# Four layers on eight cores: a third matrix's rounding on GpSimd, wider gelu and gating, norms on ScalarE

## The chip, the cores and the metric

The kernel runs on all eight cores of one Trainium2 chip. Each core works on its own four sequences of 64 tokens (two tiles of 128 tokens) and nothing is exchanged between cores. The metric is the device time of the slowest core, in microseconds; what is given for a kernel is the median of its runs.

## The reference

x has the shape (32, 64, 256), float32. Four layers are applied in turn, each added to x:

```
x = x + attention(layernorm(x), ctx)          # a: 32 heads of 8, 8 groups, causal, softmax, w_o, b_o
x = x + bit_ffn(layernorm(x))                 # b
x = x + wkv(layernorm(x), ctx)                # c: weighted sums over the earlier tokens, per channel
x = x + fp8_ffn(layernorm(x))                 # d
```

Layer b quantises its activations to integers in -128..127 by the row's largest magnitude, and its three weight matrices (256 x 1024 or 1024 x 256) to -1, 0, 1: with s = 1 / mean(|w|), w becomes clip(round(w s), -1, 1) / s. It computes silu(q(x) Wg) * (q(x) Wu), an RMS norm with a weight, a second quantisation and the product with Wd. Layer c computes, for keys k (the norm of x) and values v (ctx), y = sum(exp(decayed k) v) / sum(exp(decayed k)), with an extra weight u on the current token. Layer d casts activations and weights to fp8 and computes (gelu(x W0) * (x W1)) Wl. Each layernorm is (x - mean) / sqrt(var + 1e-5) over the 256 columns.

## The kernel before

Each engine has its own list of instructions in a fixed order, written out by hand at the end of its block: GpSimd in lines 338 to 381, TensorE in 653 to 760, ScalarE in 896 to 969, VectorE in 1223 to 1387. An instruction is issued when all before it on its engine are, and when its semaphore has the value that its `_wait_ge` names. So the order within an engine, and the semaphores between engines, set what runs when. t is the tile (0 or 1), and the two tiles are worked on in turn, with one being ahead. SyncE's queue loads x, the context, the weights of a, then raw8 (weights of layer d, float32) and raw (weights of layer b) matrix by matrix; it stores each tile at the end, once d_x4 says that its last sum is done.

The weights of b are made ternary on the chip, w being the matrix (0 gate, 1 up, 2 down) and h a half of 1024 columns. `w_add_columns` (L826, ScalarE) sums magnitudes, `w_add_rows` (L567, TensorE) adds over the partitions, `w_mean` (L1061 to 1063, VectorE) makes wsc (the mean), winv (its inverse) and wsq (wsc / 127). `w_round` (L833, ScalarE) adds the constant 12582912 to w * winv, which rounds it; `w_signs` (L837, ScalarE) takes that constant off and the sign. The weights of d are brought to fp8 values: `w_clip` (L1070, VectorE) gives the part within 128, `w_beyond` (L844, ScalarE) and `w_at_least_one` (L1075, VectorE) the factor for what lies beyond, `w_join` (L317, GpSimd) multiplies them, in 24 pieces of 256 columns.

Stage a: `a_centre`, `a_turn_x`, `a_queries`, `a_keys_values`, then scores twice (by query for the row maxima, `a_maxima`, L1027, and by key for `a_exp`, L818), in four chunks a tile; `a_low` (L1041) splits the exponentials, `a_weigh_values` sums the values, `a_turn_heads`, `a_take_heads` (L822), `a_output` (L556) and `a_sum` (L1057) end the layer. `a_bias` (L293, GpSimd) has added b_o to x before.

Each norm runs `statistics` (L983), `mean_and_variance` (L986) and `variance` (L989) on VectorE, `root` (L288, a power of -0.5 of one column) on GpSimd, and for c and d `normalise` (L992) on VectorE. In b the mean is taken off by `b_centre` (L1078, VectorE), and the root goes into the scales, which are one-column operations: `b_scale` (L1085), `b_scales` (L1089, 1090), `b_inverse_scale`, `b_factor`, then `b_integers` (L1111) writes int16 that `b_turn` turns and `b_take` (L847, ScalarE) copies out. `b_up` (L587) gives gate and up products in banks of 512 columns, `b_silu` (L852, ScalarE) and `b_gated` (L1115, VectorE) multiply them, `b_squares` (L860) sums the squares; `b_rms_scale` (L1102) and `b_mean_square` (L1096, 1099) on VectorE and `b_rms` (L326, 327) on GpSimd make the RMS factor. `b_weigh` multiplies by the weight, half of it on GpSimd (L322) and half on VectorE (L1121); `b_largest` (L1125), `b_largest_scaled`, `b_hidden_scale`, `b_hidden_inverse`, `b_hidden_factor` and `b_hidden_integers` (L1144) quantise again, `b_turn_hidden`, `b_take_hidden` (L863), `b_down` (L604) and `b_sum` (L1148) end the layer.

Stage c: `c_turn`, `c_key` (L1154), `c_enter` and `c_take_now` (exponentials on ScalarE), running sums as scans (L1162, L1172), `c_inverse` (L1184), `c_quotient` (L1192), `c_turn_back` and `c_sum` (L1196). `keeps` (L307, GpSimd) scales the decays that the scans use, `rates` (L297 to 301) makes what c needs of w and u. Stage d: `d_turn`, `d_take` (L887), `d_up` (L640) in four parts of a tile, each with 256 columns of both products in one bank, `d_gelu` (L890, ScalarE) and `d_gated` (L1199, VectorE) on 256 columns each, four steps that round to fp8 values (`d_powers`, `d_constants`, `d_put_on`, `d_take_off`, L1208 to L1218) in parts of six and two of the eight chunks, `d_down` (L650), `d_out` and `d_sum`.

Between the steps TensorE multiplies zeros (L390, `clock_start`, `clock_heads` and so on) so that it isn't idle; nothing reads these products.

## Time and profile before

| | us |
|---|---|
| runs (three), median | 89.44 to 90.56, 90.32 |
| the profiled execution, its time | 90.37 |
| its span on core 4, the slowest | 88.8 |
| spans of all cores | 86.4 to 88.8 |
| busy in the span: TensorE | 62.2 (70%) |
| VectorE | 66.9 (75%) |
| ScalarE | 53.2 (60%) |
| GpSimd | 37.5 (42%) |

The profile shows one execution on its slowest core. Times in it count from the span's start, and the execution's own time is longer than the span by what lies around it. A matmul's end is modelled, and the zero products are part of TensorE's busy time. Records of neighbouring instructions on an engine overlap by some tenths of a microsecond, so the distance from start to start tells what one costs its engine. "idle before" is time in which the engine waited, with the instruction that released it.

### The profile page before, as it was taken

How to read it: one execution, taken by the hardware profiler on the slowest of the kernel's cores; microseconds unless marked ns; L12 is line 12 of the kernel's file. 1: busy time of each engine (PE TensorE's matmuls, PEld its weight loads, DVE VectorE, ACT ScalarE, POOL GpSimd, SP SyncE). 2: the span in 40 equal slices, each digit the busy share in tenths (PEclk: the TensorE clock that was granted, in tenths of full speed). 3: DMA queues.
4: the chain of work that ended last, by engine and by line, in shares of the span. 5: the costliest groups of instructions: out<-in, count | busy, mean ns of one | idle time of the engine just before them, and what ended most of it. 6: DMA issues, size and time to landing. Idle time of an engine off the chain costs nothing.

```text
span 88.8 us, 1631 instructions; the slowest of 8 cores (86.4 to 88.8 us)
## 1 busy us (share of the span) xinstructions
PE 62.2 (70%) x496; PEld 34.9 (39%) x496; DVE 66.9 (75%) x182; ACT 53.2 (60%) x94; POOL 37.5 (42%) x66
## 2 busy tenths in 40 slices
PE   2269199995888754997986797919801599839940
PEld 0034178542446443554332243404400333728530
DVE  0122323399999959879889999979879999699960
ACT  0621135869969999999998998916200400956030
POOL 6520002000000089999776999970540049620000
PEclk9999999999999995559999999996597557999998
DMA  0989999999999840000000000000000000000002
GB/s 1 172 221 185 267 280 339 332 347 338 297 336 332 334 166 17 0 0 0 0 0 11 0 0 0 0 0 0 0 0 0 4 0 0 7 0 0 0 28 90
DMA packets 2746, 9.12 MB, mean 103 GB/s; under 512 B 433, under 2 KB 1330, under 8 KB 1970
## 3 DMA queue, kind: packets, MB, share of 16 engines
q1 hardware_dynamic: 2304, 8.82, 32.2%
q10 hardware_dynamic: 434, 0.20, 0.9%
q8 instruction: 4, 0.07, 0.3%
q14 instruction: 4, 0.03, 0.1%
HBM read 8.75 MB, written 0.26 MB: 101 GB/s over the span
## 4 chain that ended last, share of the span: by engine, by line
POOL 24%; DVE 24%; PE 18%; issue 13%; DMA 9%; ACT 7%; SPq 2%; POOLq 0%; DVEq 0%
POOL w L317 12%; DMA wkv<-in_w_kv 9%; PE bank L390 4%; ACT soft L818 3%; DVE soft L1199 3%; DVE late L1184 2%; PE bank L428 2%; POOL keep L307 2%; PE bank L604 2%; POOL b_hw L322 2%; POOL c_rs L288 2%; POOL bs L326 2%; PE bank L465 2%; DVE soft L1041 1%; POOL wless L297 1%
## 5 line engine op out<-in xcount | busy, mean ns | idle before, releaser
L390 PE MATMUL bank<-zeros 128*128 128x512 bf16 x76 | 25.9, 467 | 2.6 <-POOL half L271 1.8
L317 POOL TENSOR_TENSOR w<-w_near,w_ratio 128x256 bf16<-128x256 fp8e4 x24 | 16.7, 716 | 17.5 <-DVE w_near L1070 17.5
L390 PEld LDWEIGHTS bank<-zeros 128*128 128x128 bf16 x76 | 8.4, 115 | 10.5 <-issue 6.6
L833 ACT ACTIVATE raw<-raw,winv 128x1024 f32<-128x1024 f32 x6 | 6.9, 1176 | 0.0
L1041 DVE TENSOR_TENSOR soft<-soft 128x512 f16<-128x512 f32 x8 | 5.7, 746 | 1.4 <-ACT soft L818 1.3
L844 ACT ACTIVATE w_ratio<-raw 128x1024 fp8e4<-128x1024 f32 x6 | 6.5, 1087 | 0.0
L837 ACT ACTIVATE tern<-raw 128x1024 bf16<-128x1024 f32 x6 | 6.5, 1079 | 0.0
L826 ACT ACTIVATE tern<-raw 128x2048 bf16<-128x2048 f32 x3 | 5.8, 1928 | 0.0
L818 ACT ACTIVATE soft<-bank,pad_col 128x512 f32<-128x512 f32 x8 | 5.2, 702 | 0.9 <-PE bank L526 0.9
L1027 DVE TENSOR_REDUCE nmx<-bank 128x8 f32<-128x512 f32 x8 | 5.2, 680 | 0.5 <-PE bank L498 0.5
L334 POOL TENSOR_TENSOR late<-late,ctxT 128x256 f32<-128x256 f32 x2 | 1.8, 886 | 8.1 <-DVE late L1177 8.1
L288 POOL TENSOR_TENSOR a_rs<-a_ve,half 128x1 f32<-128x1 f32 x2 | 1.1, 569 | 9.1 <-DVE a_ve L989 9.1
L556 PE MATMUL bank<-tail,att 128*128 128x256 f32 x8 | 3.2, 539 | 2.2 <-ACT att L822 2.2
L587 PE MATMUL bank<-tern,b_qT 128*128 128x512 bf16 x16 | 3.9, 378 | 1.1 <-ACT b_qT L847 1.1
L872 ACT ACTIVATE c_in<-c_k 128x256 f32<-128x256 f32 x2 | 0.8, 410 | 6.3 <-DVE c_k L1154 6.3
L887 ACT ACTIVATE d_xT<-bank 128x256 fp8e4<-128x256 f32 x2 | 0.8, 383 | 6.2 <-PE bank L623 6.2
L640 PE MATMUL bank<-d_xT,w 128*128 128x128 fp8e4 x64 | 3.9, 219 | 0.7 <-ACT d_xT L887 0.7
L999 DVE TENSOR_TENSOR k<-bank,k 128x64 bf16<-128x64 f32 x2 | 0.4, 224 | 5.2 <-ACT k L781 5.2
L609 PE MATMUL bank<-cf,b_c 128*128 128x128 f32 x4 | 0.9, 302 | 4.8 <-DVE b_c L992 4.8
L1075 DVE TENSOR_SCALAR w_ratio<-w_ratio 128x1024 fp8e4<-128x1024 fp8e4 x6 | 4.2, 706 | 0.0
L1070 DVE TENSOR_SCALAR w_near<-raw 128x1024 fp8e4<-128x1024 f32 x6 | 4.1, 682 | 0.0
L640 PEld LDWEIGHTS bank<-d_xT,w 128*128 128x128 bf16 x64 | 3.6, 98 | 1.0 <-issue 0.9
(154 smaller groups left out, 159.1 us busy)
## 6 DMA issues: line engine op xcount, KB each, us to landing
...
```

Source lines behind the costliest of these rows:

```text
L317: G.tensor_tensor(w8[:, w, part], w_near[:, w, part], w_ratio[:, w, part], ALU.mult)._wait_ge(E["w_top"], 2 * w + h // 4 + 1).then_inc(E[" ...
L390: mm(bank[at][:], zeros[:, 0:P], zeros[:], start=True, stop=True)
L640: last = mm(bk[:, (2 * a + h) * P:(2 * a + h + 1) * P], wg8[:, a, i, (2 * j + h) * P:(2 * j + h + 1) * P], d_xT[:, t, i, :], start=(i == 0 ...
L818: A.activation(probs[:, t, c, :], score_bank(TILES * G4 + n)[:], ACT.Exp, bias=pad_col[:, t:t + 1], scale=SCALE)._wait_ge(E["a_st"], n + 1 ...
L826: A.activation(tern[:, w, :], raw[:, w, :], ACT.Abs, accum_out=asum[:, w:w + 1])._wait_ge(E[loaded], 16).then_inc(E["w_abs"], 1)
L833: A.activation(w_half(w_rnd, w, h), w_half(raw, w, h), ACT.Identity, bias=ROUND, scale=winv[:, w:w + 1])._wait_ge(E["w_inv"], w + 1).then_ ...
L837: A.activation(w_half(tern, w, h), w_half(w_rnd, w, h), ACT.Sign, bias=-ROUND)._wait_ge(E["w_rnd"], 2 * w + h + 1).then_inc(E["w_tern"], 1)
L844: A.activation(w_ratio[:, w, part], raw8[:, w, part], ACT.Abs, scale=1.0 / E4_TOP, saturate=False).then_inc(E["w_far"], 1)
L1027: V.tensor_reduce(nmx[:, t, c * 8:(c + 1) * 8], score_bank(i)[:].rearrange("p (r m) -> p r m", m=S), X, ALU.max, negate=True)._wait_ge(E[" ...
L1041: V.tensor_tensor(p_low[:, t, c, :], probs[:, t, c, :], p_high[:, t, c, :], ALU.subtract)._wait_ge(E["a_exp"], t * G4 + c + 1).then_inc(E[ ...
L1070: V.tensor_scalar(w_near[:, w, part], raw8[:, w, part], -E4_TOP, E4_TOP, ALU.max, ALU.min, saturate=False).then_inc(E["w_clip"], 1)
L1075: V.tensor_scalar(w_ratio[:, w, part], w_ratio[:, w, part], 1.0, None, ALU.max, saturate=False)._wait_ge(E["w_far"], 2 * w + h + 1).then_i ...
```

## The change

On GpSimd: `w_round_down` rounds matrix 2 in four parts of 512 columns (ScalarE's w_round(2,0) and w_round(2,1) go), and `b_scales`, `b_rms_scale` and `b_mean_square` move there from VectorE. `mean_off` is new: it writes the negative mean of c or d. wsq is gone; 1/127 is a constant of each user. On ScalarE: `b_centre` writes mean - x (b_factor has the opposite sign), and `normalise` for c and d is now two passes, `centre` (adds the negative mean) and `normalise` (multiplies by the root). In d, gate and up products have a bank each, `d_up` runs in two parts, and `d_gelu` and `d_gated` take 512 columns. The fp8 rounding takes tile 0 in one part of eight chunks and tile 1 in two of four. The order of all four lists changes.

```
-            w_round(2, 0)          # ScalarE's list, and w_round(2, 1) further on
+            def w_round_down(h):
+                part = slice(h * HC * D // 4, (h + 1) * HC * D // 4)
+                G.tensor_scalar(w_rnd[:, 2, part], raw[:, 2, part], winv[:, 2:3], ROUND, ALU.mult, ALU.add)._wait_ge(E["w_inv"], 3).then_inc(E["w_rnd2"], 1)
+            def mean_off(t, s):
+                G.tensor_scalar(ln_off[s][:, t:t + 1], ln_mv[s][:, t, 0:1], -1.0, None, ALU.mult)._wait_ge(E[f"{s}_aggr"], t + 1).then_inc(E[f"{s}_off"], 1)
+            def b_scales(t):
+                pool.wait_ge(E["w_scale"], 2)
+                G.tensor_scalar(bs[:, t, 4:5], wsc[:, 0:1], bs[:, t, 1:2], 1.0 / Q_MAX, ALU.mult, ALU.mult)._wait_ge(E["b_dq"], t + 1)
+                G.tensor_scalar(bs[:, t, 5:6], wsc[:, 1:2], bs[:, t, 1:2], 1.0 / Q_MAX, ALU.mult, ALU.mult).then_inc(E["b_cu"], 1)
+            def b_rms_scale(t):
+                G.tensor_scalar(bs[:, t, 17:18], bs[:, t, 5:6], bs[:, t, 5:6], 1.0 / HID, ALU.mult, ALU.mult)._wait_ge(E["b_cu"], t + 1).then_inc(E["b_c2"], 1)
+            def b_mean_square(t, j):      # as before, on GpSimd
...
```

GpSimd's list, up to the root of d, is now:

```
root(0,a) root(1,a) w_join(0,0) w_join(0,1) w_join(0,2) rates w_round_down(0) w_round_down(1) w_round_down(2)
w_join(0,3) a_bias(0) w_join(0,4) a_bias(1) w_join(0,5) root(0,b) w_join(0,6) b_scales(0) root(1,b) b_rms_scale(0)
w_join(0,7) w_round_down(3) w_join(1,0) w_join(1,1) b_scales(1) b_weigh(0) b_mean_square(0,0) b_mean_square(0,1)
w_join(1,2) w_join(1,3) b_rms(0) b_weigh(1) b_down_scale(0) b_rms_scale(1) b_mean_square(1,0) b_mean_square(1,1)
b_rms(1) w_join(1,4) w_join(1,5) b_down_scale(1) mean_off(0,c) root(0,c) keeps w_join(1,6) w_join(1,7)
mean_off(1,c) root(1,c) c_values_now(0) c_values_now(1) mean_off(0,d) root(0,d) w_join(2,0..3) mean_off(1,d) root(1,d) w_join(2,4..7)
```

```
+            def b_centre(t):                # ScalarE
+                A.activation(b_c[:, t, :], x_all[:, t, :], ACT.Identity, bias=ln_mv["b"][:, t, 0:1], scale=-1.0)._wait_ge(E["b_aggr"], t + 1).then_inc(E["b_cen"], 1)
+            def centre(t, s, dst):
+                A.activation(dst[:, t, :], x_all[:, t, :], ACT.Identity, bias=ln_off[s][:, t:t + 1])._wait_ge(E[f"{s}_off"], t + 1).then_inc(E[f"{s}_cen"], 1)
+            def normalise(t, s, dst):
+                act.wait_ge(E[f"{s}_cen"], t + 1)
+                A.activation(dst[:, t, :], dst[:, t, :], ACT.Identity, scale=ln_rs[s][:, t:t + 1])._wait_ge(E[f"{s}_rstd"], t + 1).then_inc(E[f"{s}_xh"], 1)
```

ScalarE's list between the first exponential and stage d:

```
a_exp(0,0) a_exp(0,1) w_round(0,0) a_exp(0,2) a_exp(0,3) w_add_columns(2) a_exp(1,0..3) w_beyond(1,0) w_round(0,1) w_round(1,0) w_round(1,1)
a_take_heads(0) w_signs(0,0) w_signs(0,1) w_signs(1,0) a_take_heads(1) b_centre(0) w_signs(1,1) w_beyond(1,1) w_beyond(2,0) b_centre(1)
b_take(0) b_silu(0,0) b_silu(0,1) b_take(1) b_squares(0,0) b_silu(1,0) b_squares(0,1) b_silu(1,1) w_signs(2,0) w_signs(2,1) b_squares(1,0) b_squares(1,1)
b_take_hidden(0,0) b_take_hidden(0,1) w_keep centre(0,c) normalise(0,c) b_take_hidden(1,0) b_take_hidden(1,1) c_enter(0) c_take_now(0)
centre(1,c) normalise(1,c) w_beyond(2,1) c_enter(1) c_take_now(1) centre(0,d) normalise(0,d)
```

VectorE's list loses the moved operations. Within it, w_at_least_one(0,0) and (0,1) leave the row maxima of stage a, w_clip(0,0) enters them, b_scale(0) follows a_sum(1), b_sum(1) stands right behind c_key(0), and w_at_least_one(2,1) and w_clip(2,1) stand right ahead of the first d_gated. On TensorE, a_output(0) follows the last a_weigh_values of tile 1, and c_turn(0) stands ahead of b_down(1):

```
             variance(1, "d")
+            w_at_least_one(2, 1)
+            w_clip(2, 1)
             d_gated(0, 0)
```

## Rows read from the trace of the kernel before

**Rows 1.** Spans of the cores: span, mean granted TensorE clock.

```profile
core 4: 88.8 us, clock 0.900
```

**Rows 2.** Core 4 by stage: length; busy per engine (instructions); clock; DMA share, GB/s.

```profile
0.00:25.26 25.26, 17.79 (x140) 10.19 (x141) 11.62 (x33) 12.52 (x26) 3.81 (x17) 1.00 0.88 257
25.26:44.17 18.91, 14.82 (x168) 9.08 (x167) 16.27 (x48) 18.91 (x25) 12.21 (x19) 0.82 0.35 123
44.17:57.15 12.98, 10.36 (x56) 4.56 (x55) 12.49 (x34) 12.38 (x23) 11.47 (x15) 1.00 0.01 2
57.15:64.27 7.12, 4.79 (x25) 2.44 (x23) 6.17 (x17) 2.77 (x6) 3.37 (x7) 0.76 0.00 0
64.27:75.86 11.59, 6.16 (x19) 2.45 (x19) 10.98 (x23) 1.31 (x4) 5.02 (x8) 0.71 0.00 1
75.86:88.80 12.94, 8.29 (x92) 6.19 (x92) 9.39 (x31) 5.32 (x13) 1.58 (x3) 0.97 0.07 22
```

**Rows 3.** The chain that ended last: start, length, what.

```profile
36.76 0.44 POOL grow L301
...
62.37 1.88 PE bank L604 x8
...
64.27 0.49 DVE x_all L1148
```

**Rows 4.** ScalarE in order of time: start, length, line, operation, idle before.

```profile
25.26 2.42 ACT L818 ACTIVATE soft<-bank,pad_col 128x512 f32<-128x512 f32 x4 [0.89 <-PE bank L526]
...
43.13 1.19 ACT L833 ACTIVATE raw<-raw,winv 128x1024 f32<-128x1024 f32 x1
44.17 0.41 ACT L847 CAST b_qT<-bank 128x256 bf16<-128x256 int16 x1
44.60 1.28 ACT L852 ACT_TABLE_LOAD   x1
...
48.30 0.69 ACT L852 ACTIVATE soft<-bank,bs 128x512 f32<-128x512 f32 x1 [0.24 <-PE bank L587]
```

**Rows 5.** TensorE in order of time: the output products of stage a.

```profile
34.64 2.07 PE L556 MATMUL bank<-tail,att 128*128 128x256 f32 x4 [1.56 <-ACT att L822]
...
41.44 1.13 PE L556 MATMUL bank<-tail,att 128*128 128x256 f32 x4 [0.63 <-ACT att L822]
```

**Rows 6.** VectorE in order of time, stages b and c.

```profile
59.28 0.41 DVE L992 TENSOR_SCALAR b_c<-x_all,c_mv,c_rs 128x256 f32<-128x256 f32 x1 [0.44 <-POOL c_rs L288]
59.60 0.48 DVE L1144 TENSOR_SCALAR b_hq<-b_hw,bs 128x512 int16<-128x512 f32 x1
...
68.59 0.36 DVE L1154 TENSOR_TENSOR c_k<-bank,grow 128x256 f32<-128x256 f32 x1
...
69.32 0.42 DVE L1192 TENSOR_TENSOR c_y<-late 128x256 f32<-128x256 f32 x1
...
74.94 0.86 DVE L1192 TENSOR_TENSOR c_y<-late 128x256 f32<-128x256 f32 x1
```

**Rows 7.** Groups by line and shape: count, busy us, mean ns, idle before.

```profile
L317 POOL TENSOR_TENSOR w<-w_near,w_ratio 128x256 bf16<-128x256 fp8e4 x24 | 16.7, 716 | 17.5 <-DVE w_near L1070 17.5
...
L270 POOL MEMSET zeros<- 128x512 bf16 x1 | 0.5, 524 | 0.4 <-POOLq L1391 0.4
...
L1089 DVE TENSOR_SCALAR bs<-wsq,bs 128x1 f32<-128x1 f32 x2 | 0.4, 200 | 0.0
```

**Rows 8.** Single lines of GpSimd: ns min/median/max, first and last start.

```profile
L317 POOL TENSOR_TENSOR w<-w_near,w_ratio x24: 631/639/1153, 31.4 to 76.3; 128x256 bf16<-128x256 fp8e4 x24
L322 POOL TENSOR_TENSOR b_hw<-b_h,lnw x2: 1268/1460/1652, 47.4 to 50.6; 128x512 f32<-128x512 f32 x2
L307 POOL TENSOR_SCALAR keep<-keep,wkeep x2: 1024/1075/1126, 53.7 to 54.7; 128x128 f32<-128x128 f32 x2
L298 POOL TENSOR_SCALAR wmore<-tail x1: 624/624/624, 34.5 to 34.5; 128x2 f32<-128x2 f32 x1
L327 POOL TENSOR_TENSOR bs<-bs x2: 189/189/189, 52.9 to 57.2; 128x1 f32<-128x1 f32 x2
```

391 lines of the change are left out of this document (186 added, 205 removed).

## The prediction

> **What bounds the kernel now.** I read first the spans of the cores [rows 1]: the page shows core 4, the slowest, 88.8 us. Then the busy time by stage [rows 2], cut at five marks: the first exponential (25.26 us), the copy of the turned integers of stage b, tile 0 (44.17), the statistics of c, tile 0 (57.15), the residual sum of b, tile 1 (64.27), the turn back of c, tile 1 (75.86). Between 25.26 and 44.17 ScalarE is busy for 18.91 of 18.91 us, VectorE for 16.27. From 44.17 on VectorE sets the pace: 12.49 of 12.98, 6.17 of 7.12, 10.98 of 11.59 us, and 9.39 of the last 12.94, of which some 2 us are the output transfer. So: ScalarE up to 44 us, VectorE after it. The chain of waits says much the same, but it runs through GpSimd in the middle; where it crosses to tile 1 it goes from the root for c through b's product (8 matmuls, 1.88 us) to the residual sum at 64.27 [rows 3].
>
> The kernel's own time in this execution is 90.37 us, 1.6 us above its span; it stands at the median of the runs (90.32), so a gain counted in the trace is taken off 90.37.
>
> **Start, to the first exponential.** No work is removed; the order changes. Tile 1's centring, turn, keys and values come before tile 0's queries are turned, and ScalarE takes both absolute passes over w_ratio behind the last key copy. ScalarE waited 0.89 us in front of the first exponential [rows 4]. In the new order its two passes of 1.9 us with column sums end at about 24.4, and the first scores by key are ready at 24.2 (the two half-passes that VectorE no longer makes there are 0.6 us each). Gain 0.9 us.
>
> **ScalarE, 25 to 44 us.** One rounding pass goes (1.19 us long, 1.04 from start to start [rows 4]), and two centrings of 256 columns come: 0.4 us each by the copy of the same size [rows 4], 0.7 as they follow each other. w_round(0,0) now stands ahead of the third exponential and waits some 0.3 us for the mean. ScalarE alone would reach b_take(0) at 44.17 - 0.9 - 1.04 + 0.7 + 0.3 = 43.2. But the data comes later: a_take_heads(0), which ran ahead of exp(1,3), now runs behind it and four weight passes (36.6 in my walk), its product takes from 1.1 (tile 1) to 2.1 us (tile 0) [rows 5], and b_scale(0) is now queued behind a_sum(1) on VectorE. This gives b_take(0) between 43.5 and 44.8. I take 43.8, a gain of 0.4, and keep both ends (+0.7 to -0.6).
>
> **VectorE, 44.17 to the quotient of c, tile 1 (end 75.8) [rows 6].** Gone: b_centre(1), 0.3; three of the four normalisations of c and d (one step takes 0.33, from 59.28 to 59.60 [rows 6]), 1.0; eight one-column operations (b_scales(1) 2, b_rms_scale 2, b_mean_square 4), 0.12 to 0.2 each by the row of 0.20 [rows 7] and the overlap of neighbours, 1.2 together. Moved behind the quotient: w_clip(2,1) and w_at_least_one(2,1), 0.6 each, 1.2. w_at_least_one(1,1) comes into the stretch and w_clip(1,1) leaves it: nothing. With the 0.4 of before: 0.4 + 0.3 + 1.0 + 1.2 + 1.2 = 4.1 us, if nothing new is waited for. The three subtractions of wsq go too, on no path.
>
> **What it adds on GpSimd.** Fourteen one-column scalar operations and four roundings of 512 columns. No row has either; bounds from the nearest [rows 7, 8]. One column: below, 0.19 (one-column product of two tensors); above, 0.62 (two columns, same kind of operation). I take 0.30, since the second 64-column scaling was done in 0.44 [rows 3], columns included. Rounding: below, 0.52 (512 columns filled, nothing read); above, 4.3 (four times the 1.075 us of 128 columns of keep). A product that reads two tensors of 512 columns has 1.27 in its quiet instance [rows 8]; one that reads one should lie between 0.52 and 1.27: 1.0. The keep rows are inflated, I think, as VectorE's 512-column passes ran at the same time. The Trainium skill (GPSIMD Engine Reference, Engine selection) says that one-input operations run at roughly line rate on GpSimd; by it the rounding would be an estimated 0.5 to 0.8 us and the sum the same, because it is hidden.
>
> Where they stand: three roundings wait for w_mean(2) (about 32.3 us), behind them a_bias(0), a_bias(1) and the root of b. At 1.0 each GpSimd reaches the root at 38.5 and waits there until 41.5: cover of some 2.7 us, up to 1.9 per rounding. Then b_scales(0) (covered by ScalarE's table load of 1.28 [rows 4]), root(1,b), the fourth rounding, three joins of 0.64 and b_scales(1), done at 47.7; ScalarE wants it at 47.7 for silu(1,0), which ran at 48.30 before [rows 4]: no loss. The means of squares, b_rms and b_weigh(1) end at 53.1, and VectorE wants b_weigh(1) at 53.8. b_rms(1) ends at 55.1 where VectorE wants it at 55.2. So at 0.30 GpSimd is just in time everywhere; this is the weak place. With it tile 1's second integers end at 58.0, not 60.08 [rows 6].
>
> **c and d's norms on ScalarE.** ScalarE was busy 2.77 of 7.12 and 1.31 of 11.59 us there [rows 2], so two passes of 0.4 cost nothing but latency: centring runs beside the root, scaling takes 0.45 where VectorE took 0.41. mean_off stands ahead of the root on GpSimd and delays it by 0.15; twice on the path (c and d of tile 1), 0.3. The residual b_sum(1) comes at 60.3 instead of 64.27, c_key(1) at 65 instead of 68.59 [rows 6], and VectorE is then the bound again.
>
> **Shared work time.** GpSimd gets 8.2 us more (4 x 1.0 + 14 x 0.3). VectorE's product of two SBUF tensors takes 0.42 us alone and 0.86 beside joins [rows 6]. That is rare: the joins have a mean of 0.716 [rows 7] against a median of 0.639 [rows 8], so about a tenth of GpSimd's time there is spent held up. I put half of a tenth of the 8.2 us on VectorE, 0.4; with what the walk loses at b_gated (0.3) the 4.1 becomes 3.4 at the quotient.
>
> **d.** The two moved half-passes come back right ahead of the first gating: +1.2. normalise(1,d) goes, 0.33; gating is 4 x 0.6 instead of 8 x 0.33: -0.24. By the sum d is 0.6 longer, and 0.1 of it lies in VectorE's idle time: +0.5. The last part of d_y is now half a tile instead of a quarter, four matmuls of 0.13 behind it instead of two; that is inside the 0.5. The table load of Gelu (1.28) ran in front of the first gelu; now it lies under c_turn_back(1).
>
> **Sum.** 3.4 - 0.5 - 0.3 = 2.6 us; 90.37 - 2.6 = 87.8.
>
> **Rivals.**
> (1) One-column operations on GpSimd cost 0.45 to 0.6. Ten of them lie in one row between b_scales(1) and b_rms(1); each 0.1 moves b_rms(1) by 1 us, and from 0.3 on nothing covers it. At 0.45 the gain falls by 1.7 (89.4), at 0.55 it is gone (90.5). For: no scalar operation on GpSimd has a row under 0.44. Against: all rows ran beside VectorE's wide passes. Chance 0.20.
> (2) GpSimd and VectorE hold each other up. From the 0.86 beside 0.42: if half of the 8.2 us doubles what VectorE does at the time, 3 us or more of the sum are lost: 90.4 to 91.2. Against: the joins' mean is only 12% above their median [rows 7, 8]. Chance 0.08. The Trainium skill (Perfetto Trace Analysis, Optimizing Scalar/DVE Operations) says that the two share an SBUF port, and moving work between them might not help; by that rule it would be this rival.
> (3) The other side: the roundings cost what keep's columns cost. At 4.3 us three of them end at 45.2, the joins and both a_bias lie behind, and the root of b comes at 48.5 instead of 41.9. The start of b and all behind it slips by 6.6: 94 us. It begins at 1.9 us each, eats the gain at 2.8 and makes it slower by 2% at 3.4. Against: the 64-column row of the same operation, 0.44. Chance 0.08.
> (4) Identity isn't in the loaded table of Gelu, and the norm of d, tile 1, costs two loads of 1.28 more: 90.3. For: no row has Identity behind Gelu. Against: it ran behind Exp and Silu with no load of its own, the four loads are accounted for by the functions. Chance 0.03.
> (5) All waits close and the first-order sum holds (4.1 and more): 86.2 or less. 0.03.
>
> **How the numbers follow.** Forecast, 86.3 to 88.5, 0.58. The forecast's own range comes from b's start (+-0.6), the one-column price (0.2 to 0.35) and the contention (0.2 to 1.0). The range 86.3 to 90.3 adds rivals 1 and 4 and leaves out rivals 3 and 5 and most of 2. 2% is 1.8 us, about what a measurement of this kernel can tell from no change: faster (below 88.5) is the forecast and rival 5, 0.61; within 2% are rivals 1, 2 and 4, 0.31; slower is rival 3, 0.08.
>
> **What would show it.** First exponential near 24.4. A rounding on GpSimd near 1.0 and one-column operations near 0.3 from start to start. GpSimd idle before the root of b. b_take(0) near 43.8; b_sum(1) between 60 and 61.5; c_key(1) near 65; the quotient of tile 1 ending at 72.4; first gating near 75; no table load behind the first gelu. The prediction is wrong if VectorE shows waits on GpSimd at b_hidden_scale or ScalarE at silu(1,0), or if a_bias is late for a_sum(0).

## The result, and the profile after

The changed kernel takes 91.58 us (median of four runs, 90.57 to 91.61), the kernel before 89.94 beside it (four runs, 89.44 to 90.56). The ratio is 1.0148, with a 95% interval of 1.0082 to 1.0215: 1.5% slower. Forecast were 87.8 us and a range that ends at 90.3. The time is outside the range, on the other side, and the sections below show which terms of the sum were off. Some executions of any kernel are in a slower state, in which the cores of one die show a lower clock: the ratios here are taken without them, the times and spans with them, and the profiled execution of the kernel before is one.

The profiled execution took 91.61 us. These are the spans of three of its cores.

```profile
core 0: 86.2 us, clock 0.921
core 1: 90.0 us, clock 0.848
...
core 7: 86.8 us, clock 0.912
```

Core 1 is the slowest, and the page shows it. The cores do the same work and differ by 3.8 us. They reach the first exponential after 21.6 to 24.0 us, and need 19.4 to 21.5 us from there to the take of b, tile 0. The second is shortest on cores 0 and 7, whose granted clock in that stretch was 0.82, and longest on core 1 with 0.60. The mean clock of the whole span doesn't rank the cores: in the kernel before, the fastest core (86.4 us) had 0.840. So a single slowest core is a poor witness for a term of half a microsecond. What follows is read on each of the eight cores, between eight events, and averaged; the next fence is core 1 cut at five of them (columns as in [rows 2]).

```profile
0.00:23.95 23.95, 18.02 (x140) 10.40 (x141) 10.37 (x31) 12.73 (x26) 3.81 (x17) 1.00 0.87 254
23.95:45.41 21.46, 18.65 (x169) 10.52 (x169) 17.34 (x44) 19.07 (x26) 16.90 (x22) 0.60 0.39 127
45.41:58.40 12.99, 9.41 (x51) 4.39 (x52) 12.17 (x24) 10.67 (x20) 12.13 (x23) 1.00 0.01 2
58.40:63.30 4.90, 3.18 (x23) 1.68 (x22) 2.59 (x10) 3.32 (x9) 4.90 (x10) 1.00 0.00 0
63.30:74.92 11.62, 7.13 (x24) 2.80 (x22) 11.31 (x25) 4.76 (x12) 5.52 (x10) 0.71 0.00 0
74.92:90.00 15.08, 9.89 (x92) 7.49 (x92) 10.31 (x24) 5.68 (x10) 5.22 (x8) 0.89 0.06 19
```

The cuts are the first exponential, the take of b (tile 0), the residual sum of b (tile 0), that of tile 1, the end of the quotient of c (tile 1). The third mark of [rows 2] is the norm's statistics, half a microsecond behind the residual sum of b. Three stretches stand out against [rows 2]. In the second, ScalarE is no longer busy throughout (19.07 of 21.46, before 18.91 of 18.91), and TensorE's granted clock is 0.60, before 0.82. In the third GpSimd is as busy as VectorE. The last is 2.1 us longer than the 12.94 of before, from nearly the same mark.

The means over the eight cores, of before, after and each run of the next section. T0 is b_take(0), S0 and S1 are the residual sums of b, K1 is c_key(1), Q1 the end of the quotient of c, tile 1, E the end of the last residual sum of d. All but the last three columns are of one profiled execution. "Span" is the mean span of all cores in all runs, less that of the kernel before in the same set of runs (86.8 to 87.0); it is steadier than a slowest core, and a difference of 0.3 us or less means little. Where no ratio is given, there were too few runs for one.

```
                       first exp  ->T0   ->S0   ->S1   ->K1   ->Q1   ->E    span   time   ratio (95%)
before                   24.10   19.17  12.40   7.62   4.32   7.21  10.86    -    89.94
after                    22.89   20.40  12.98   5.26   4.18   7.45  13.16  +1.4   91.58  1.015 (1.008-1.022)
a1_passes_back           22.65   20.70  12.96   5.58   4.20   7.46  12.09  +0.4   90.51  1.013 (1.001-1.025)
a2_norm_behind_gelu      22.80   20.24  13.04   5.23   4.19   7.45  12.77  +0.8   91.24  1.018 (1.006-1.030)
a3_heads_early           22.41   20.52  12.98   4.98   4.21   7.47  13.19  +1.3   93.07
a4_all_three             22.63   20.13  12.99   5.19   4.23   7.47  11.74  -0.2   90.41
a5_tile0_first           22.03   19.70  13.98   4.90   4.21   7.47  13.20  +1.3   90.63  1.005 (1.000-1.010)
b1_wide_alone            24.23   18.94  12.39   7.57   4.32   7.21  11.30  +0.3   90.42  1.004 (1.000-1.007)
b2_norms_alone           23.47   20.19  12.37   8.19   3.96   6.71  11.70  +1.5   91.22  1.016 (1.011-1.020)
b3_scales_alone          24.03   19.03  13.59   8.48   4.31   7.21  11.15  +2.3   92.21  1.025 (1.018-1.032)
b4_round_alone           23.45   19.16  14.63   7.09   4.31   7.21  10.95  +1.9   91.76  1.023 (1.017-1.030)
c1_scales_back           22.47   20.35  15.34   4.51   4.21   7.48  13.18  +3.0   93.03  1.031 (1.023-1.040)
c2_a1_a2_a5              22.91   19.81  14.17   5.24   4.20   7.45  11.77  +0.2   89.82  1.002 (0.991-1.012)
c3_and_scales_back       22.30   19.53  16.34   4.67   4.36   7.45  11.68  +1.7   91.30  1.015 (1.005-1.024)
d1_start_alone           22.40   19.73  12.37   7.51   4.32   7.21  10.93  -0.3   89.32  0.996 (0.992-1.000)
d2_d_norms_on_vector     22.56   19.61  14.23   5.39   4.23   8.01  11.77  +0.9   90.78
d3_narrow_too            22.48   19.81  13.97   5.31   4.18   8.01  11.96  +1.1   90.77  1.012 (1.005-1.018)
d4_rounding_back         22.45   22.70  12.75   5.26   4.19   7.45  13.14  +2.7   92.93  1.034 (1.027-1.041)
d5_joins_ahead           22.25   19.54  14.52   5.21   4.29   8.12  10.95  +0.3   90.34
d6_heads_too             22.63   19.48  14.17   5.12   4.25   8.13  10.90  -0.4   90.33
```

Read the second line against the first. The start gains 1.2 us. The way to T0 loses 1.2. From T0 to Q1, 31.55 has become 29.87, a gain of 1.7. Stage d loses 2.3. Together +0.6 in the two profiled executions, and +1.4 over all runs; the execution of before that was profiled has a mean span of 87.8 against 87.0 over its runs, so the first of the two sums flatters the change. The start also varies most from one execution to the next: the kernels whose start is that of the kernel before (the first line and b1 to b4) lie at 23.45 to 24.23, all with the new order at 22.03 to 22.91.

Tile 0's way to b_take(0), on core 1. First ScalarE (columns as in [rows 4]).

```profile
23.95 1.26 ACT L856 ACTIVATE soft<-bank,pad_col 128x512 f32<-128x512 f32 x2 [0.25 <-PE bank L568]
...
35.55 0.40 ACT L860 COPY att<-bank 128x256 f32<-128x256 f32 x1
35.81 2.99 ACT L875 ACTIVATE tern<-raw 128x1024 bf16<-128x1024 f32 x3
39.73 0.37 ACT L860 COPY att<-bank 128x256 f32<-128x256 f32 x1 [0.94 <-PE bank L590]
40.44 0.51 ACT L886 ACTIVATE b_c<-x_all,b_mv 128x256 f32<-128x256 f32 x1 [0.33 <-DVE b_mv L1040]
...
44.28 0.51 ACT L886 ACTIVATE b_c<-x_all,b_mv 128x256 f32<-128x256 f32 x1 [0.49 <-DVE b_mv L1040]
45.41 0.37 ACT L897 CAST b_qT<-bank 128x256 bf16<-128x256 int16 x1 [0.62 <-PE bank L613]
```

TensorE, same core.

```profile
36.89 0.47 PE L582 MATMUL bank<-vbd,soft 128*128 128x18 bf16 x12 [0.89 <-DVE soft L1091]
37.22 2.05 PE L598 MATMUL bank<-tail,att 128*128 128x256 f32 x4
...
41.20 1.91 PE L598 MATMUL bank<-tail,att 128*128 128x256 f32 x4
```

And VectorE.

```profile
39.31 0.42 DVE L1107 TENSOR_TENSOR x_all<-x_all,bank 128x256 f32<-128x256 f32 x1 [1.03 <-PE bank L598]
...
43.15 0.42 DVE L1107 TENSOR_TENSOR x_all<-x_all,bank 128x256 f32<-128x256 f32 x1 [1.69 <-PE bank L598]
...
43.95 0.20 DVE L1131 TENSOR_SCALAR bs<-bs,b_rs 128x1 f32<-128x1 f32 x1
```

ScalarE has the heads of tile 0 at 35.55, but the product that needs them starts at 37.22, because a_weigh_values(1,3) stands ahead of it and waits for a_low(1,3), which VectorE makes behind two half-passes. The product takes 2.05 us at the low clock, so a_sum(0) runs at 39.31. Then tile 0 waits for tile 1: b_scale(0) (43.95) is queued behind a_sum(1) (43.15), in front of which VectorE stands idle for 1.69 us. ScalarE's waits in these lines are 2.63 us. That is core 1. The stretch from the exponential to T0 depends on the clock: in the kernel before it took 18.9 us on the five cores with 0.82 there and 19.4 to 19.9 on the three with 0.61 to 0.65; now it takes 19.44 on the two with 0.82 and 20.1 to 21.5 on the six with 0.60 to 0.68. So 0.5 us of the loss stands at the same clock, and the rest comes with the low clock, which now holds on more cores and costs each more.

The new work of GpSimd on the same core.

```profile
32.42 4.80 POOL L320 TENSOR_SCALAR raw<-raw,winv 128x512 f32<-128x512 f32 x3
...
41.54 0.57 POOL L288 TENSOR_TENSOR b_rs<-b_ve,half 128x1 f32<-128x1 f32 x1 [1.14 <-DVE b_ve L1043]
...
44.24 0.27 POOL L344 TENSOR_SCALAR bs<-wsc,bs 128x1 f32<-128x1 f32 x1 [1.53 <-DVE bs L1131]
44.48 0.27 POOL L345 TENSOR_SCALAR bs<-wsc,bs 128x1 f32<-128x1 f32 x1
...
46.34 0.69 POOL L320 TENSOR_SCALAR raw<-raw,winv 128x512 f32<-128x512 f32 x1
...
76.64 1.34 POOL L292 TENSOR_SCALAR d_off<-d_mv 128x1 f32<-128x1 f32 x1 [0.62 <-DVE d_mv L1040]
```

Three roundings beside VectorE's passes take 1.6 us each, the one alone 0.69. A one-column operation costs 0.24 from start to start. But a negation of one column, 0.29 to 0.51 us in its three other places, takes 1.34 us while VectorE makes w_at_least_one(2,1) and w_clip(2,1).

The same thing from VectorE's side: its groups by shape, between T0 and S1.

```profile
L1124 DVE TENSOR_SCALAR w_ratio<-w_ratio 128x1024 fp8e4<-128x1024 fp8e4 x2 | 2.8, 1381 | 0.0
...
L1162 DVE TENSOR_SCALAR bs<-bs 128x1 f32<-128x1 f32 x2 | 0.4, 214 | 0.5 <-POOL bs L335 0.4
```

The same group in the kernel before, core 4, in the same stage:

```profile
L1075 DVE TENSOR_SCALAR w_ratio<-w_ratio 128x1024 fp8e4<-128x1024 fp8e4 x2 | 1.4, 682 | 0.0
```

Two half-passes of w_at_least_one take 1381 ns in the mean (1.12 and 1.64 us) instead of 682. That is 1.4 us more work on the engine that sets the pace; how much of it moved the end is asked below.

The stretch from T0 to S1 in the changed kernel, VectorE on core 1, shows where it ends up waiting.

```profile
58.20 0.21 DVE L1162 TENSOR_SCALAR bs<-bs 128x1 f32<-128x1 f32 x1 [0.36 <-POOL bs L335]
58.40 0.48 DVE L1177 SCALAR_TENSOR_TENSOR x_all<-bank,bs,x_all 128x256 f32<-128x256 f32 x1
...
62.16 0.42 DVE L1183 TENSOR_TENSOR c_k<-bank,grow 128x256 f32<-128x256 f32 x1 [1.57 <-PE bank L651]
63.30 0.48 DVE L1177 SCALAR_TENSOR_TENSOR x_all<-bank,bs,x_all 128x256 f32<-128x256 f32 x1 [0.71 <-PE bank L646]
```

S0 (58.40) now stands behind b_largest_scaled(1) and b_hidden_scale(1), which wait for GpSimd; in the kernel before it stood ahead of both. That alone puts the mark some 0.9 us later (from tile 1's b_largest to S0 it takes 2.0 us instead of 1.1), so the growth of the way to S0 is one of order. Marks that kept their place are tile 1's second b_largest, 10.96 us behind T0 in the mean where it was 11.27, and the end of tile 1's last b_hidden_integers, 15.17 where it was 15.90. Behind it VectorE waits 1.57 us for the product that c_key(0) reads and 0.7 to 1.5 us for b's product of tile 1.

Last, the page's lines of the slices (40 of 2.25 us): TensorE's busy tenths and its granted clock.

```profile
PE   2669499978859989699766695856621999459960
...
PEclk9999999999985555555999999999995559995899
```

The clock is at the lower of its two levels (1.2 GHz instead of 2.4) from the 13th to the 19th slice, 27 to 43 us. It fell within the 12th slice, in which TensorE was busy for 5 tenths; in the two ahead of that it was busy for 8.

### The profile page after: what moved, and what is told of

Read it like the earlier page. It is cut to its first block, busy times and chain, and to the rows that moved or that the text cites. A ratio compares the mean times of both kernels' runs of the same rounds, so it can differ in the third digit from the quotient of the medians.

```text
span 90.0 us, 1632 instructions; the slowest of 8 cores (86.2 to 90.0 us)
## 1 busy us (share of the span) xinstructions
PE 66.3 (74%) x496; PEld 37.3 (41%) x496; DVE 64.1 (71%) x155; ACT 56.2 (62%) x98; POOL 48.5 (54%) x84
## 4 chain that ended last, share of the span: by engine, by line
DVE 26%; PE 25%; POOL 18%; issue 9%; ACT 8%; DMA 8%; SPq 2%; POOLq 1%; DVEq 0%; ACTq 0%
DMA wkv<-in_w_kv 8%; POOL w L326 6%; PE bank L432 6%; PE bank L598 4%; PE bank L682 4%; DVE late L1213 4%; ACT soft L856 3%; DVE soft L1091 3%; POOL b_hw L331 3%; DVE nmx L1077 3%; PE bank L470 2%; PE bank L692 2%; ACT tern L864 2%; DVE w_near L1119 2%; DVE w_ratio L1124 2%
## 5 line engine op out<-in xcount | busy, mean ns | idle before, releaser
L326 POOL TENSOR_TENSOR w<-w_near,w_ratio 128x256 bf16<-128x256 fp8e4 x24 | 18.4, 785 | 16.3 <-DVE w_ratio L1124 16.3
L1124 DVE TENSOR_SCALAR w_ratio<-w_ratio 128x1024 fp8e4<-128x1024 fp8e4 x6 | 5.9, 990 | 0.0
L682 PE MATMUL bank<-d_xT,w 128*128 128x128 fp8e4 x64 | 5.1, 255 | 0.7 <-POOL w L326 0.7
L320 POOL TENSOR_SCALAR raw<-raw,winv 128x512 f32<-128x512 f32 x4 | 5.5, 1381 | 0.0
L682 PEld LDWEIGHTS bank<-d_xT,w 128*128 128x128 bf16 x64 | 4.8, 117 | 0.9 <-issue 0.9
L582 PEld LDWEIGHTS bank<-vbd,soft 128*128 128x128 bf16 (+1 forms) x96 | 3.3, 107 | 3.0 <-issue 3.0
L871 ACT ACTIVATE raw<-raw,winv 128x1024 f32<-128x1024 f32 x4 | 4.4, 1168 | 0.0
L563 PE MATMUL bank<-cb 128*128 128x256 bf16 x16 | 3.5, 339 | 1.3 <-DVE cb L1083 1.2
L842 ACT ACTIVATE q<-bank,a_rs 128x256 bf16<-128x256 f32 x4 | 1.7, 470 | 4.2 <-PE bank L497 4.2
L582 PE MATMUL bank<-vbd,soft 128*128 128x18 bf16 x96 | 3.4, 176 | 0.9 <-DVE soft L1091 0.9
```

What stands on the lines that cost most here:

```text
L326: G.tensor_tensor(w8[:, w, part], w_near[:, w, part], w_ratio[:, w, part], ALU.mult)._wait_ge(E["w_top"], 2 * w + h // 4 + 1).then_inc(E[" ...
L582: last = mm(bank[3 + t][:, j * 18:(j + 1) * 18], part[:, t, c, here], vbd[:, t, v, g, :, :].rearrange("p b d -> p (b d)"), start=(part is ...
L682: last = mm(bk[:, h * P:(h + 1) * P], wg8[:, a, i, (4 * j + h) * P:(4 * j + h + 1) * P], d_xT[:, t, i, :], start=(i == 0), stop=(i == DC - 1))
L1124: V.tensor_scalar(w_ratio[:, w, part], w_ratio[:, w, part], 1.0, None, ALU.max, saturate=False)._wait_ge(E["w_far"], 2 * w + h + 1).then_i ...
```

## The experiments

The a and c kernels edit the changed kernel, the b kernels make one part of the change alone in the kernel before; of the d kernels the first edits the kernel before, the others the changed one.

**The moved half-passes, ahead of c_key(0) again.**

```
+            w_clip(2, 1)              # VectorE, ahead of c_key(0); gone ahead of d_gated(0, 0)
+            w_at_least_one(2, 1)
+            w_beyond(2, 1)            # ScalarE, behind b_take_hidden(0, 1)
```

> The changed kernel with w_clip(2,1) and w_at_least_one(2,1) moved from ahead of the first d_gated to ahead of c_key(0), where VectorE waited 1.6 us, and w_beyond(2,1) ahead of w_keep on ScalarE. From the end of tile 1's quotient to the last sum, every core took 10.86 us before and 13.0 to 13.3 us after. Theory A (order): the two half-passes cost twice there, 1.2 us themselves and by holding GpSimd's mean_off(1,d) and root; that stretch falls to 11.3 to 11.9 us and the kernel by 1.2 to 1.7. Theory B (width): 512-column gelu and gating are the loss; the stretch stays above 12.5 and the kernel gains under 0.6 us.

Stage d 12.09 instead of 13.16, the way to S1 +0.3. The span falls by 1.1 us. The passes cost on the path nearly what the prediction priced (1.2), and the hole that they were moved out of had covered all but 0.3 of them.

**The norm of d, tile 1, behind the second gelu.**

```
             d_gelu(0, 1)
+            centre(1, "d", d_x)       # were ahead of d_gelu(0, 1)
+            normalise(1, "d", d_x)
```

> The changed kernel with centre(1,d) and normalise(1,d) behind d_gelu(0,1) on ScalarE, not ahead of it. VectorE waited 1.10 us for d_gelu(0,1). Theory A (order): that wait goes, the stretch from the quotient to the last sum falls by 0.6 to 1.1 us (to about 12.1), and the kernel with it. Theory B (width): the second gating comes sooner, but tile 1's d_up and its wide gelu set the end; under 0.3 us.

Stage d 12.77, so 0.4 of its length was this, less than the first theory's 0.6 to 1.1. In the changed kernel VectorE waits for the second gelu, which stands behind both passes of the norm on ScalarE.

```profile
77.86 0.68 DVE L1229 TENSOR_TENSOR soft<-bank,soft 128x512 bf16<-128x512 f32 x1
79.64 0.69 DVE L1229 TENSOR_TENSOR soft<-bank,soft 128x512 bf16<-128x512 f32 x1 [1.10 <-ACT soft L940]
```

**Tile 0's heads early.** a_output(0) ahead of the last a_weigh_values of tile 1, a_take_heads(0) ahead of w_round(1,0), both a_bias ahead of the roundings, a_sum(0) ahead of w_at_least_one(1,0), w_clip(1,0) behind a_low(1,3).

> The changed kernel with tile 0's heads early: a_take_heads(0) ahead of w_round(1,0), a_turn_heads(0) and a_output(0) ahead of the fillers and of the last a_weigh_values, both a_bias ahead of the roundings on GpSimd, a_sum(0) and its statistics ahead of w_at_least_one(1,0), a_low(1,3) ahead of w_clip(1,0). Theory A: from the first exponential to b_take(0), 19.4 to 21.5 us after against 18.9 to 19.9 before, falls to 18.5 to 19.5 on the cores with a low clock, and the kernel by 0.8 to 1.5 us. Theory B: ScalarE's own work sets b_take(0); the gain is under 0.4 us.

The way to T0 isn't shorter (20.52 against 20.40). On core 4 a_sum(0) now ran at 34.76, but b_centre(0) stood behind a_take_heads(1) and b_scale(0) behind a_sum(1), as in the changed kernel. The four runs spread from 91.24 to 93.42 us, so the time of 93.07 says little.

```profile
38.54 0.37 ACT L860 COPY att<-bank 128x256 f32<-128x256 f32 x1 [1.24 <-PE bank L590]
38.81 0.51 ACT L886 ACTIVATE b_c<-x_all,b_mv 128x256 f32<-128x256 f32 x1
```

**The three together.**

> The three reorderings together. Theory A: the gains add, 2.5 to 4 us off the changed kernel, 87.5 to 89, faster than the kernel before. Theory B: under 1.2 us, 90.3 or more.

Stage d 11.74: the two gains in d add (1.42). Two of its runs took 88.92 and 89.02 us, the other two 91.80 and 92.12, so the median says little, and the span ties with before. The two short ones are some 0.8 us below the kernel before; more runs of this kernel might show a small gain, and nothing here rules it out.

**Tile 0's scales ahead of tile 1's sum.**

```
             a_sum(0) ... b_largest_of_x(0)
+            b_scale(0) b_inverse_scale(0) b_factor(0) b_integers(0)     # were behind a_sum(1)
             a_sum(1)
```

with b_take(0) ahead of b_centre(1) on ScalarE, b_turn(0) ahead of two zero products on TensorE.

> The changed kernel with b of tile 0 freed from tile 1: variance(0,b) ahead of w_clip(1,1), b_scale(0) to b_integers(0) ahead of a_sum(1) on VectorE, b_take(0) ahead of b_centre(1) on ScalarE, and two of the fillers (four products of zeros) between a_output(1) and b_up(0,0) left out, one moved behind b_turn(0). Heads early (the third reordering) changed nothing: 20.5 us from the first exponential to b_take(0), 20.4 after. Theory A (tile 0 queued behind a_sum(1), which is late when TensorE's clock is low): the stretch falls by 1.0 to 1.6 us, to 19 to 19.4, and mean spans by as much. Theory B (ScalarE's own passes): it falls by at most 0.6, ScalarE being free at b_take(0) for 0.6 us after.

T0 comes 0.7 earlier behind the exponential (1.0 to 1.6 was the theory), and the way to S0 is 1.0 longer: nothing is left. VectorE waits 1.1 us further on for silu(1,0). So b_take(0) alone isn't what the end of b, tile 0, hangs on. One more thing is in this trace: the second half-pass takes 0.68 us here on all cores, not 1.64, and S0 isn't sooner for that either.

**Each part alone in the kernel before.** b1: D_BANKS, D_PARTS, d_up, d_gelu, d_gated and the rounding parts of the change. b2: b_centre, centre, normalise on ScalarE, mean_off on GpSimd. b3: b_scales, b_rms_scale, b_mean_square on GpSimd. b4: w_round_down in four places between GpSimd's joins.

> The kernel before with one part of the change: gate and up products in banks of their own, gelu and gating on 512 columns, the fp8 rounding in parts of 8, 4 and 4 chunks. Every core took 10.86 us from the quotient of tile 1 to the last sum; with the three reorderings the changed kernel still takes 11.7. Theory A (width is neutral, only order cost): 10.6 to 11.0 here. Theory B (the wide parts cost 0.5 us or more, since a gating waits for both wide products and the last product has four matmuls behind the last part): 11.3 to 11.9, and the kernel is slower by 0.4 to 1.0 us.

> The kernel before with one part: b_centre, centre and normalise on ScalarE, mean_off on GpSimd. Theory A: VectorE is relieved of 2.4 us of passes, but each norm has a hop more; the kernel is 0 to 1 us faster, most of it between b_take(0) and the quotient. Theory C: the hops (mean_off ahead of the root, two passes of 0.5 us on ScalarE) cost more than the passes give, 0.5 to 1.5 us slower.

> The kernel before with one part: b_scales, b_rms_scale and b_mean_square on GpSimd. In the changed kernel such an operation has 0.22 to 0.24 us from start to start in pairs, and b_hidden_scale waits for the chain. Theory A: VectorE gives up 12 short operations, 1.2 us, but b's stretch from b_take(0) to the first b_sum grows by 0 to 0.6 us; the whole within 0.5 us. Theory C: GpSimd, also with the joins, becomes the bound of b: 1 us or more slower.

> The kernel before with one part: the third matrix rounded on GpSimd in four parts, ScalarE's two passes gone. In the changed kernel a part took 0.66 us alone and 1.6 us beside VectorE's passes over SBUF. Theory A: ScalarE reaches b_take(0) 1.0 us sooner and the kernel gains 0.5 to 1.0 us. Theory C: the data, not ScalarE, is late there, or GpSimd's root of b comes later: within 0.3 us or slower.

b2, b3 and b4 lose by 1.5 to 2.3 us of span. b1 ties in time (its interval holds 1.000), and its span is 0.3 longer; in d the width costs 0.44 (11.30 against 10.86), where the sum had a gain of 0.24. The norms cost 1.0 up to T0, 0.57 between the sums of b and up to 0.8 in d, and give 0.86 between S1 and Q1. The scales cost 2.1 between T0 and S1, the rounding 2.2 up to S0. In that last kernel, core 4, the wait shows on VectorE.

```profile
44.34 0.21 DVE L1092 TENSOR_SCALAR bs<-bs,b_rs 128x1 f32<-128x1 f32 x1 [1.34 <-POOL b_rs L288]
```

The root of b, tile 1, stood behind a rounding of 0.69 and two joins of 0.86 that b's next step doesn't need. So I read it as a matter of the operations' place more than of their length; b4 with other places wasn't tried, and the four places were chosen for this kernel's lists, so b4 doesn't price the places of the change.

**The one-column operations back on VectorE, in the changed kernel.**

```
-            b_scales(t) b_rms_scale(t) b_mean_square(t, 0) b_mean_square(t, 1)      # GpSimd
+            the same on VectorE, at the places of the kernel before
```

> The changed kernel with b_scales, b_rms_scale and b_mean_square back on VectorE, at about the places that they had. From b_take(0) to the first b_sum it took 12.98 us, before 12.40; b3 alone took 13.6. Theory A (the chain on GpSimd is the loss): 12.3 to 12.6, and the stretch to the second b_sum within 0.2 of 5.3; mean span 0.4 to 1.0 us less. Theory C (the joins and roundings around it are): 12.8 or more.

Slower by another 1.5 us: T0 to S0 grows by 2.4, and S0 to S1 gives 0.7 back. In the new order these operations are well placed on GpSimd. Seven of them lie between T0 and S0 and take 1.0 us together from start to start (core 2). The rest isn't separated: shared time and a late product are both in the trace. On that core VectorE's weighing ran beside GpSimd's.

```profile
51.78 1.62 DVE L1142 TENSOR_TENSOR b_hw<-b_h,lnw 128x512 f32<-128x512 f32 x1
...
58.01 0.48 DVE L1169 SCALAR_TENSOR_TENSOR x_all<-bank,bs,x_all 128x256 f32<-128x256 f32 x1 [0.85 <-PE bank L621]
```

**Combinations.** c2 is the passes back, the norm behind the gelu and tile 0 first; c3 is c2 with the one-column operations on VectorE.

> The weight passes back, the norm behind the wide gelu and tile 0 first, together in the changed kernel. Theory A (three separate delays): mean span 1.3 us (first two, 11.74 for the last stretch) and 1.0 to 1.5 (third) under the changed kernel's 88.4: 85.5 to 86.3, and the time 88.0 to 89.2, faster than before by 0.7 to 2 us. If the slower tile 1 takes the third back: mean span 86.8 or more.

> The same with the one-column operations on VectorE as well. Theory A: 0.3 to 0.8 us under c2, mean span near 85.3. Theory C: no gain over c2, since VectorE gets 1.2 us of work back.

c2 ties with the kernel before (1.002). c3 loses 1.5 us against it, as c1 did against the changed kernel.

**The start's order alone.** In the kernel before, the lists of stage a up to the first exponential take the order of the change.

```
+            a_turn_x(1) a_keys_values(1) a_turn_queries(0) ... a_turn_keys(0)      # TensorE
+            a_take_keys(1) a_take_queries_turned(0) ... w_beyond(0, 0) w_beyond(0, 1)   # ScalarE
```

> The kernel before with one thing of the change alone: the order of stage a's lists up to the first exponential (tile 1's centring, turn, keys and values ahead of tile 0's queries, both absolute passes over w_ratio behind the last key copy, w_at_least_one(0,0) and (0,1) out of the row maxima, w_clip(0,0) into them). Nothing is moved to another engine. Theory: in the kernel before ScalarE has no idle time between the first exponential and b_take(0), so the 1.2 us that this order gains at the first exponential (24.10 to about 22.9, mean of the cores) is kept: from the exponential to b_take(0) 19.2 as before, the rest unchanged, mean span 85.8 against 87.0, time about 88.8 to 89.3. Rival: the time from the first exponential to b_take(0) is bound by something that doesn't start earlier (TensorE at its low clock, VectorE's passes), and grows to 20.0 to 20.4 as in the changed kernel; then the mean span stays at 86.8 to 87.2.

0.996, with an interval that just ends at 1.000: the only one of these kernels whose interval lies below no change; among this many kernels, one such interval can be chance. Of the gain at the exponential 0.56 is lost again before T0, by waits of 0.5 to 0.7 in all on each core, for the turned heads of tile 0 (on cores 1 and 5 for the most part earlier, at an exponential); here core 4.

```profile
23.51 2.46 ACT L818 ACTIVATE soft<-bank,pad_col 128x512 f32<-128x512 f32 x4 [0.25 <-PE bank L526]
...
33.28 0.37 ACT L822 COPY att<-bank 128x256 f32<-128x256 f32 x1 [0.67 <-PE bank L548]
...
43.28 0.36 ACT L847 CAST b_qT<-bank 128x256 bf16<-128x256 int16 x1
```

In the kernel before that copy found its data ready on every core. ScalarE was the bound because nothing that it takes was late, and 1 us earlier something is. By its span this start is worth 0.3 us; with the 0.5 given back, some 0.8 at the exponential, less than the 1.7 of the profiled pair.

**The rounding back on ScalarE, in the changed kernel.** Two passes of 1024 columns, ahead of w_beyond(2,0) and of w_signs(2,0).

> The changed kernel with the third matrix's rounding on ScalarE again, as two passes of 1024 columns: the first ahead of w_beyond(2,0), the second ahead of the signs of the third matrix; the four on GpSimd are gone. Theory (the roundings cost GpSimd 1.6 each beside VectorE and push a_bias and b's roots, but not the path): ScalarE has 1.04 more before b_take(0), part of it in waits that it has now, so from the exponential to b_take(0) 20.8 to 21.4 against 20.4, and the middle is 0 to 0.4 shorter; mean span 0.2 to 0.8 longer than 88.44. Rival (the roundings hold up tile 0's bias and VectorE): from the exponential to b_take(0) 20.0 or less, and the mean span 0.3 or more shorter.

Both guesses missed: the way to T0 grew by 2.3 us. The 1.04 of the pass is in it, and ScalarE waited longer for the heads of tile 1 (core 1):

```profile
40.23 0.37 ACT L851 COPY att<-bank 128x256 f32<-128x256 f32 x1 [2.44 <-PE bank L581]
```

So in the changed order the roundings on GpSimd are worth over 1 us, though each takes 1.6. Why that wait grew from 0.94 isn't settled. The last a_low of tile 1 took 1.12 us there beside a join, and 0.67 on core 1 of the changed kernel; but on three cores of the changed kernel it took 1.12 too, and the wait was 0.65 to 1.82 there, against 2.2 to 2.5 on all cores here.

**What is left of d's loss.** d2 is c2 with d's norms as one step on VectorE, d3 is d2 with stage d 256 columns wide.

> The changed kernel with VectorE's two half-passes of matrix 2 ahead of c_key(0) again, tile 0's scales of b ahead of a_sum(1), and the norms of d, both tiles, as one step on VectorE (that of tile 1 between the first two gatings); c's norms stay on ScalarE, gelu and gating stay 512 columns wide. Theory: what is left of the loss in d with the passes moved back (11.77 from the quotient of c, tile 1, to the last sum against 10.86) is half the width (11.30 with the width alone) and half the norm on ScalarE, so this gives 11.3, and the mean span falls by 0.5 against the run of the same kernel with the norms on ScalarE (86.96): 86.4. Rival: the norm's engine doesn't matter behind the first gelu, the rest is shared work time beside the joins: 11.7 to 11.8 and 86.9.

> As the run with d's norms on VectorE, and gelu and gating 256 columns wide with the fp8 rounding in parts of six and two chunks, so that stage d is that of the kernel before. Theory: d is 10.9 long, and what the change gains ahead of it shows: 1.2 at the first exponential, minus 0.6 until b_take(0), 0.5 until the quotient of c, tile 1; together 1.1, mean span 85.9, time 88.9 to 89.3, faster than the kernel before by about 1%. Rival: d stays at 11.3 or more, since the joins of matrix 2 now run in it beside VectorE, and the kernel ties with the one before.

Neither theory held. With everything in d as before it still takes 11.96, 1.1 more than the kernel before. VectorE in d3, core 4, shows where:

```profile
76.65 0.67 DVE L1046 TENSOR_SCALAR a_x<-x_all,d_mv,d_rs 128x256 f32<-128x256 f32 x1
...
77.91 1.30 DVE L1241 TENSOR_SCALAR soft<-soft 128x768 uint16<-128x768 uint16 x2
```

and GpSimd, same core:

```profile
76.54 2.60 POOL L326 TENSOR_TENSOR w<-w_near,w_ratio 128x256 bf16<-128x256 fp8e4 x4
```

The last four joins run beside stage d. In the kernel before they were over ahead of its last root. The norm takes 0.67 us against 0.41 there, d_powers 1.30 against 0.49: 1.07 us of the 1.1. The lines of the kernel before, core 4:

```profile
78.33 0.41 DVE L992 TENSOR_SCALAR a_x<-x_all,d_mv,d_rs 128x256 f32<-128x256 f32 x1
...
79.32 0.49 DVE L1208 TENSOR_SCALAR soft<-soft 128x768 uint16<-128x768 uint16 x2
```

**The joins out of stage d.**

```
+            w_join(2, 0) ... w_join(2, 3)     # GpSimd, ahead of c_values_now(1)
             c_values_now(1) ...
+            w_join(2, 4) ... w_join(2, 7)     # ahead of root(1, "d")
```

> The changed kernel with VectorE's two half-passes of matrix 2 ahead of c_key(0) again, tile 0's scales of b ahead of a_sum(1), stage d 256 columns wide, the norm of d, tile 1, as one step on VectorE (that of tile 0 stays on ScalarE), and with one thing new: the eight joins of matrix 2 are done earlier on GpSimd, four between c_values_now(0) and c_values_now(1), where it is idle for 3.7 us, four ahead of the root of d, tile 1, so that none runs beside stage d. In the run with d's norms on VectorE and the narrow width, d took 11.96 us; its first d_powers took 1.30 us against 0.49 in the kernel before and its norm 0.67 against 0.41, both beside the last four joins. Theory (shared work time with the joins is what is left of d's loss): d 10.9, its first d_powers 0.49, the quotient 7.45 as with the norm of tile 0 on ScalarE, or up to 0.4 more where the joins now run beside the scans of c; mean span 86.3 to 86.7, at or a little under the kernel before. Rival: d_powers takes 1.3 us for another reason (the first use of the rows that gating wrote), d stays at 11.7 or more, mean span 87.5.

```profile
76.07 0.40 DVE L1049 TENSOR_SCALAR a_x<-x_all,d_mv,d_rs 128x256 f32<-128x256 f32 x1
...
77.06 0.48 DVE L1244 TENSOR_SCALAR soft<-soft 128x768 uint16<-128x768 uint16 x2
```

Stage d 10.95, as in the kernel before. This settles it for the narrow stage d: the joins beside it were what remained. (The norm of tile 0 is on ScalarE again too, but it lies ahead of Q1.) The stretch to Q1 didn't come back to 7.45 (8.12): the norm of tile 0 is off VectorE again, but the joins now run beside the scans of c. The contention has moved, not gone: there the stretch is 0.7 longer, and d was 1.0 longer with the joins in it.

**Tile 0's whole chain.** d6 is d5 with the heads early, and b_centre(0) ahead of a_take_heads(1).

> As the run with the joins ahead, and tile 0's heads early: a_output(0) ahead of tile 1's last two a_weigh_values on TensorE (which wait for a_low(1,3) behind two half-passes), a_take_heads(0) ahead of two of the four weight passes, a_bias(0) and a_bias(1) ahead of the roundings, a_sum(0) ahead of w_at_least_one(1,0), and b_centre(0) ahead of a_take_heads(1). Theory (tile 0's chain to b_take(0) needs all of its places at once: with the heads early alone b_centre(0) stood behind a_take_heads(1) and b_scale(0) behind a_sum(1), with the scales early alone a_sum(0) came at 39.3): from the first exponential to b_take(0) 18.0 to 18.8 against 19.7, and half of the gain or more is still there at the residual sum of b, tile 0; mean span 0.4 to 1.0 less than with the joins alone. Rival: ScalarE and VectorE have the same work to do until the products of b, so a take that comes earlier only moves the wait: the end of b, tile 0, stays within 0.3 of where it was.

T0 at 19.48 against 19.54: nothing. The rival held: on core 2 ScalarE has 0.35 and 0.21 us of waits left between 30 and 42 us, and is the bound there again. The span is 0.4 us below the kernel before, but the time isn't: the median of 90.33 lies beside 90.38 in this set, and in the other sets the kernel before has medians of 89.6 to 90.0. No version beats the kernel before by what can be measured with certainty; d1 comes nearest.

## Why the prediction was wrong

The step that failed by most is the sum for stage d, +0.5 forecast and +2.3 measured; the next is the middle, a gain of 3.0 forecast and 1.7 measured.

**First exponential, 24.4.** Right in sign and place: 23.95 on core 1, 1.2 less in the mean, 0.9 forecast.

**b_take(0), 43.8 within 43.5 to 44.8.** It ran at 45.41 on core 1, and in the mean at 43.29 against 43.27 before: no gain instead of 0.4. The forecast gives 19.4 us from the first exponential to b_take(0), and the two cores at the clock of [rows 2] in that stretch (0.82) took 19.44; so at that clock the sum came out. What it left out is the clock. The step named the product at 1.1 to 2.1 us, and on core 1 both tiles' products ran at the low clock, 2.05 and 1.91 us, where [rows 5] had the second at 1.13. The six cores at 0.60 to 0.68 took 20.1 to 21.5 us, and core 1 is one of them. The step also didn't name one queue: a_output(0) stands behind a_weigh_values(1,3), and so behind two half-passes of VectorE; a3 took it out of that queue and gained nothing, so it isn't what decides here.

**The middle, from b_take(0) to the quotient of c, tile 1.** The forecast has 28.6 us for it (43.8 to 72.4) where [rows 2] and [rows 6] have 31.6, a gain of 3.0; it fell by 1.7, to 29.87. Two steps failed. The first is "shared work time", put at 0.4 us on VectorE from a mean and a median of the joins, which is GpSimd's side. Tile 1's second integers were to end 14.2 us behind b_take(0) (58.0 less 43.8) and ended at 15.17, so 1.0 is missing there. In the same stretch two half-passes took 1381 ns each instead of 682, 1.4 us. That fits, but it isn't shown to be the cause: where the second half-pass is back at 0.68 (a5, c2, d2, d3, d5), VectorE waits 1.1 us for silu(1,0) and is no sooner, and in d4 four cores with the first at 0.69 and the second at 1.39 need 12.4 us to S0, two with 1.12 and 1.38 need 12.7, so 0.43 us more of the pass cost 0.25. The second step is the residual sum b_sum(1), forecast 2.3 us behind these integers; it came 3.06 behind them, as VectorE waited for b's product. That wait is where w_clip(2,1) and w_at_least_one(2,1) had stood, so their 1.2 was booked as a gain ahead of the quotient, when with them back (a1) the way to it grew by 0.3 only. The stretch to c_key(1) gave half a microsecond back: 4.18 and then 7.45, forecast 4.7 and 7.4. The one-column price (0.24 start to start, 0.3 forecast, and some 0.18 idle behind one that the next reads) and the bound of the rounding (0.69 and 1.6, 1.0 forecast) were good enough: GpSimd still waited 1.14 us for the root of b. But one of the prediction's own signs of being wrong is there on all cores: VectorE waits 0.36 us for GpSimd at b_hidden_scale(1).

**Stage d, +0.5.** It was +2.3, the largest miss. By the experiments: the moved passes 1.1 (priced 1.2); the norm ahead of the second gelu 0.4 (priced as latency only, when the second gelu stands behind it on ScalarE); the width 0.4 when it is alone, where the sum had -0.24; and the joins beside d, 1.0 (d3 against d5), which the sum put at nothing: it counts no join in d at all. The last two aren't additive: with the joins there, going back to the narrow form gained nothing (11.77 to 11.96), and only with the joins gone does d measure 10.95. The wide form without the joins wasn't run, and why the width costs 0.4 alone stays open.

**The rivals.** Rival 2 (GpSimd and VectorE hold each other up, 90.4 to 91.2, chance 0.08) is shown in d (1.0 us, d3 against d5), and it fits the 1.0 missing in the middle. The measured 91.58 lies above its range, as the moved passes and the norm ahead of the gelu come on top. It was given a small chance because only the joins' mean was looked at. SBUF — State Buffer of the Trainium skill (Who interferes with whom) says that VectorE and GpSimd share one pair of ports as an exclusive lock: a VectorE instruction in a two-port mode and a GpSimd instruction block each other for a whole instruction, and one with two inputs in SBUF contends with a GpSimd instruction that reads SBUF. The pairs above agree: 0.49 and 1.30 us for the same d_powers, 682 and 1381 ns for the same half-pass. Rival 1 (dear one-column operations) didn't happen, nor rival 3: the roundings end at 37.2. GPSIMD Engine Reference (3.1 Elementwise) of the Trainium skill gives 769 ns measured for 512 elements in the best case of its loop; the quiet rounding here is 0.69 us, a tenth less, and beside VectorE's passes the mean is 1.6. Rival 4 is out: no table load between Gelu and the two passes of the norm. Rival 5 is out with the time.
